# Two graph-attention layers on eight cores: last graph by halves of its nodes, b2 added to elu's result, late vectors later, score rows spread by DMA

**Profiler page.** How to read it: one execution, slowest core, us unless ns; L and a number is a source line. 1 busy time by engine, 2 the same in 40 slices (tenths; PEclk the granted TensorE clock), 3 DMA queues, 4 the chain that set the end, 5 groups by cost and what they waited for, 6 DMA issues and landing times. The chain is left out here.

```text
span 158.9 us, 3113 instructions; the slowest of 8 cores (157.6 to 158.9 us)
## 1 busy us (share of the span) xinstructions
PE 137.3 (86%) x896; PEld 120.8 (76%) x896; DVE 126.8 (80%) x436; ACT 100.7 (63%) x271; POOL 51.5 (32%) x63
## 2 busy tenths in 40 slices
PE   0749979897599999998979998999996999998882
PEld 0647557776498899997969997999985998876662
DVE  0338899999999999989769989938859958879731
ACT  1206569796728899997786985538921256658670
POOL 2101662799677305160220026000065111042110
PEclk9999999999999999999999999999999999999999
DMA  4998300000000000000000000000000000000122
GB/s 103 244 317 229 136 0 0 0 6 0 0 2 4 0 0 2 0 6 0 2 0 4 0 0 0 4 0 4 0 0 4 0 0 0 0 4 2 72 114 78
DMA packets 4220, 5.32 MB, mean 33 GB/s; under 512 B 334, under 2 KB 2668, under 8 KB 4204
## 3 DMA queue, kind: packets, MB, share of 16 engines
q1 hardware_dynamic: 4148, 5.12, 10.8%
q10 hardware_dynamic: 56, 0.01, 0.0%
HBM read 4.08 MB, written 1.05 MB: 32 GB/s over the span
## 5 line engine op out<-in xcount | busy, mean ns | idle before, releaser
L1345 PE MATMUL ps<-Wo_lo,cat_hi 128*128 128x258 f32 x64 | 18.6, 290 | 2.6 <-DVE cat_lo L1019 2.1
L898 ACT ACTIVATE work<-work,row_min_h 128x256 f32<-128x256 f32 x32 | 16.1, 510 | 4.6 <-DVE row_min_h L1176 4.4
L1176 DVE CUSTOM_DVE_ANT_0 work<-work,mask_first 128x256 f32<-128x256 f32 x40 | 17.6, 475 | 1.6 <-ACT work L890 1.6
L1345 PE MATMUL ps<-Wo_hi,cat_lo 128*128 128x258 f32 x64 | 18.1, 282 | 0.0
L1345 PE MATMUL ps<-Wo_hi,cat_hi 128*128 128x258 f32 x64 | 18.0, 282 | 0.0
L1403 PE MATMUL ps<-ident,work 128*128 128x128 f32 x96 | 15.5, 279 | 2.3 <-POOL work L799 0.8
L1202 DVE SCALAR_TENSOR_TENSOR work<-work,ps 128x512 f32<-128x512 f32 (+1 forms) x21 | 13.5, 655 | 4.2 <-POOL work L807 3.6
L807 POOL TENSOR_SCALAR work<-work 128x512 f32<-128x512 f32 x3 | 6.6, 2199 | 30.0 <-ACT work L925 30.0
L925 ACT ACTIVATE work<-ps 128x512 f32<-128x512 f32 (+1 forms) x21 | 11.8, 578 | 5.7 <-PE ps L1428 4.0
L890 ACT ACTIVATE work<-ps,fcol_heads 128x256 f32<-128x256 f32 x32 | 13.3, 483 | 3.0 <-PE ps L1393 3.0
L1403 PEld LDWEIGHTS ps<-ident,work 128*128 128x128 f32 x96 | 10.9, 140 | 5.3 <-POOL work L799 1.9
(11 more groups left out here) (149 smaller groups left out, 402.6 us busy)
## 6 DMA issues: line engine op xcount, KB each, us to landing
x_in<-in_x SPq DMA_DIRECT2D x4, 256.0 KB, 7.9
work<-in_L_gnn_W_heads SPq DMA_DIRECT2D x2, 512.0 KB, 6.7
work<-in_L_gnn_W_out SPq DMA_DIRECT2D x3, 256.0 KB, 7.9
out<-x SPq DMA_DIRECT2D x3, 256.0 KB, 2.0
adj_sb<-in_adj SPq DMA_DIRECT2D x1, 256.0 KB, 8.6
x<-in_L_gnn_W_out SPq DMA_DIRECT2D x1, 256.0 KB, 9.5
Wu<-in_L_gnn_w SPq DMA_DIRECT2D x1, 256.0 KB, 7.9
Wd<-in_L_gnn_w SPq DMA_DIRECT2D x1, 256.0 KB, 8.6
```

The costliest lines, as they stand in the source:

```text
L898: nc.scalar.activation(probs[n][:, m, :], probs[n][:, m, :], ACT.Exp, scale=-1.0, bias=row_min[n][:, m:m + 1], accum_out=row_sum[n][:, m:m ...
L1176: nc.vector.tensor_tensor_reduce(probs[n][:, m, :], probs[n][:, m, :], mask[:, m, :], -1.0, 3e38, ALU.add, ALU.min, row_min[n][:, m:m + 1] ...
L1345: ins = nc.tensor.matmul(out_ap, l, r, start=first and i == 0, stop=final and i == 2)
```

**Old kernel.**

| what | value |
|---|---|
| time, median of 3 runs (range) | 160.47 us (160.14 to 169.17) |
| the profiled execution's own time | 160.68 us |
| its span on the slowest core | 158.9 us (all cores 157.6 to 158.9) |
| TensorE (PE) busy | 137.3 us, 86% |
| VectorE (DVE) busy | 126.8 us, 80% |
| ScalarE (ACT) busy | 100.7 us, 63% |
| GpSimd (POOL) busy | 51.5 us, 32% |
| granted TensorE clock | 1.00 of full speed on the slowest core |
| a store of 256 KB, issue to landing | 2.0 us |
| `keep_clock` near the end (L1339), in the chain that ended last | 0.89 us |

**Computes.**

```python
h = relu(layernorm(x))
# L0: 4 heads, then one merging unit, then a feed-forward block
Wh = h @ W[head];  e = leaky(Wh@a1 + (Wh@a2).T, 0.01);  e = where(adj > 0, e, -1e9)
cat = concat(elu(softmax(e) @ Wh))            # 4 heads x 256 columns
out = elu(the same attention on cat, with W_out and a_out)
y = relu(out @ w1 + b1) @ w2 + b2 + out
x = x + layernorm(y) * gamma + beta
# L1: one unit of 128 columns, slope 0.2
h = relu(layernorm(x));  h2 = h @ W_last
x = x + concat(softmax(scores) @ h2, h2)
```

**Patch.**

- Graph 3's late steps (merging unit after its exp, feed-forward, both norms, last unit) are steps of their own for nodes 0 to 127 (`m0`) and 128 to 255 (`m1`), each with its own place in the order; some `m1` steps go to another engine than `m0`. The store of graph 3 is by such halves. Graph 0's first norm, its transposition and relu are halved too.
- `mean_neg` is gone: norms subtract the mean itself.
- b2 is transposed with the late vectors and added to elu's result (two ScalarE operations per graph, in graph 0 two VectorE ones); `ffn_down`'s two products with ones and GpSimd's `split_b2` are gone.
- `turn_b` and `keep_late` stand behind graph 0's `norm_x`, `turn_x` and three of its products. `keep_clock` stands first.
- For graphs 1 to 3 one step `rows` transposes the four heads' columns together into 4 partitions, a copy takes them to SBUF, one DMA to DRAM, and four DMAs read a row each back onto 128 partitions; `scores` reads SBUF.
- The order tables and PSUM places are new; GpSimd has no `scale` or `clip` any more, its `o_hi` count is 3 instead of 1.

The tables, cut (numbers: place in the engine's order for graphs 0 to 3):

```diff
 TENSOR
-    "turn_b": (4,),
+    "turn_b": (13,),
-    "turn_x": (7, 14, 37, 46),
+    "turn_x m1": (7, None, None, None),
+    "turn_x m0": (8, None, None, None),
+    "turn_x": (None, 12, 29, 52),
-    "row h1": (15, 36, 50, 80),
+    "row h1": (17, None, None, None),
+    "rows": (None, 25, 40, 63),
-    "keep_clock 0": (135,),
+    "keep_clock 0": (0,),
 VECTOR
-    "keep_late": (4,),
-    "norm_x": (5, 17, None, 71),
+    "norm_x m0": (7, None, None, None),
+    "norm_x m1": (9, None, None, None),
+    "keep_late": (27,),
+SYNC = {
+    "rows_out": (None, 0, 5, 10),
+    "spread 1": (None, 1, 9, 14),
...
+    "store m0": (None, None, None, 18),
+    "store m1": (None, None, None, 19),
+}
```

```diff
+            def rows_out(g):
...
+                sp.dma_start(rows_outside[g % 2], head_rows[g % 2][:]).then_inc(rows_stored[g % 2], 16)
+
+            def spread(g, h):
...
+                sp.dma_start(head_spread[g % 2][:, h, :], rows_outside[g % 2, h:h + 1, :].to_broadcast([P, N])).then_inc(spread_done[h][g % 2], 16)
...
+            def rows(g):
...
+                for m in range(M):
+                    last = nc.tensor.transpose(bank("rows", g)[0:H, m * P:(m + 1) * P], fcol_heads[g % 2][:, m, H:2 * H], ident[:])
...
+            def add_b2(g, m=None):
...
+                for k in range(K):
+                    last = nc.scalar.activation(elu_b2[:, k, nodes(m)], elu_from("merge")[:, k, nodes(m)], ACT.Identity,
+                                                bias=b2_col[:, k:k + 1])
...
-                for m in range(M):
-                    nc.tensor.matmul(to[m], ones_rows[:], b2_split[:], start=False, stop=False, skip_group_check=True)
...
-                nc.vector.tensor_scalar(mean_neg[n][:], moments[n][:, :, 0], -1.0, None, ALU.mult)
```

More of the change, by code:

```diff
@@ L61 @@
[L61 to L74, removed]
@@ L135 @@
[L135 to L144, removed]
+    "whole_x m0": (4, None, None, None),
+    "whole_keep 0 0": (5,),
+    "w_hi 1 0": (6,),
@@ L145 @@
+    "turn_hi last": (170, 175, 181, None),
+    "x1_keep m0": (None, None, None, 177),
+    "turn_hi last m0": (None, None, None, 184),
+    "turn_hi last m1": (None, None, None, 185),
 }
@@ new lines @@
+    "whole 1 1": (6,),
+    "turn_x": (None, 5, 3, 7),
+    "turn_b": (4,),
+    "fcol": (1, None, None, None),
+    "row h2": (1, None, None, None),
+    "row h3": (6, None, None, None),
+    "row h1": (3, None, None, None),
+    "row h0": (5, None, None, None),
+    "values 5": (None, 2, 4, 0),
+    "values 2": (None, 1, 3, 7),
+    "spread_b 0": (3,),
+    "values 0": (None, 6, 6, 4),
+    "values 1": (None, 5, 3, 3),
+    "whole 1 0": (2,),
+    "rows": (None, 3, 3, 7),
+    "turn h2": (1, 0, 5, 4),
@@ new lines @@
+    "values 3": (None, 4, 4, 6),
+    "turn h3": (2, 4, 0, 4),
+    "values 4": (None, 0, 5, 0),
+    "attend h2": (1, 1, 7, 6),
+    "turn h0": (2, 6, 4, 4),
+    "turn h1": (5, 2, 5, 7),
+    "attend h3": (7, 4, 0, 4),
+    "attend h0": (0, 6, 2, 6),
+    "attend h1": (5, 2, 1, 0),
+    "spread_b 1": (1,),
+    "merge 1": (7, 2, 0, 0),
+    "merge 0": (1, 7, 5, 4),
+    "row merge": (1, 7, 0, 0),
+    "turn merge": (5, 2, 0, None),
+    "attend merge": (7, 7, 0, None),
+    "ffn_up": (4, 7, 4, None),
@@ new lines @@
+    "ffn_down": (1, 6, 7, None),
+    "spread_b 2": (2,),
+    "turn_x1": (6, 4, 0, None),
+    "last_values 0": (6, 7, 5, 0),
+    "last_values 1": (0, 4, 0, 5),
+    "row last": (0, 4, 0, 5),
+    "turn merge m0": (None, None, None, 6),
+    "turn merge m1": (None, None, None, 5),
+    "attend merge m0": (None, None, None, 6),
+    "attend merge m1": (None, None, None, 5),
+    "turn last": (0, 6, 7, None),
+    "ffn_up m0": (None, None, None, 6),
+    "ffn_up m1": (None, None, None, 5),
+    "ffn_down m0": (None, None, None, 7),
@@ new lines, in build_gat @@
+        rows_made, rows_kept = done("pe rows"), done("act rows_keep", "dve rows_keep")
+        rows_stored = [sem(f"rows_stored{i}") for i in range(2)]
+        spread_done = [[sem(f"spread_done{h}{i}") for i in range(2)] for h in range(H)]
+        ln_chain = done("dve stats", "dve aggregate", "dve var_eps")
+        ln_rstd = done("pool rsqrt")
+        x_loaded = [sem(f"x_loaded{g}") for g in range(NB)]
+        xn_done, x1n_done = done("dve norm_x", per=M), done("dve norm_x1", per=M)
+        hT_turned, hT_hi, hT_lo = done("pe turn_x", per=M), done("act x_hi"), done("dve x_lo")
@@ L656, in elu_to, with nodes, whole_or_half, halves_of @@
             return [t[:, K * UNITS[n].head:K * (UNITS[n].head + 1), :] for t in cat]
-        def halves(n, g):
-            if n == "merge" and g in FINE:
-                return [(slice(k * N, (k + 1) * N), 1) for k in range(K)]
-            return [(slice(0, K * N), K)]
-        def attended_part(n, g, part, share):
-            return bank(f"attend {n}", g) if share == K else half_banks(f"attend {n}", g, N)[part.start // N]
+        def nodes(m):
+            return slice(0, N) if m is None else slice(m * P, (m + 1) * P)
+        def whole_or_half(of, name, g, m):
+            return of.all(name, g) if m is None else [of.half(name, g, m)]
+        def halves_of(m):
+            return range(M) if m is None else (m,)
+        def attended_in(n, g, m):
+            src = bank(f"attend {n}", g) if m is None else bank(f"attend {n} m{m}", g)[:, 0:N]
+            return src.rearrange("p (k n) -> p k n", k=K)
+        def up_in(g, m):
+            src = bank("ffn_up", g) if m is None else bank(f"ffn_up m{m}", g)[:, 0:N]
+            return src.rearrange("p (k n) -> p k n", k=K)
         def graph_rows(tensor, g):
@@ L712, in _, with rounds @@
-            sp.wait_ge(stored, 16 * (NB + 1))
+            def rounds(g):
+                return sum(1 for of in BY_DMA if of <= g and of % 2 == g % 2)
+            def rows_out(g):
+                if g - 2 in BY_DMA:
+                    for h in range(H):
+                        sp.wait_ge(spread_done[h][g % 2], 16 * rounds(g - 2))
+                for reached in rows_kept.all("rows_keep", g):
+                    sp.wait_ge(*reached)
+                sp.dma_start(rows_outside[g % 2], head_rows[g % 2][:]).then_inc(rows_stored[g % 2], 16)
@@ new lines, in spread, with store @@
+            def spread(g, h):
+                if g - 2 in BY_DMA:
+                    sp.wait_ge(*scored.whole(f"scores h{h}", g - 2))
+                sp.wait_ge(rows_stored[g % 2], 16 * rounds(g))
+                sp.dma_start(head_spread[g % 2][:, h, :], rows_outside[g % 2, h:h + 1, :].to_broadcast([P, N])).then_inc(spread_done[h][g % 2], 16)
+            def store(g, m=None):
+                for reached in result_right.all("second_half", g) + whole_or_half(result_left, "last_result", g, m):
+                    sp.wait_ge(*reached)
+                rows = slice(0, M) if m is None else slice(m, m + 1)
+                sp.dma_start(graph_rows(out, g)[:, rows, :], x1[g][:, rows, :]).then_inc(stored, 16)
@@ L787, in second_half @@
             def second_half(g):
-                pool.wait_ge(*every(last_kept, last_kept_at, g))
-                pool.wait_ge(*after(x1_done, g, per=M))
+                for reached in last_kept.every([f"last_keep {m}" for m in range(M)], g) + x1_done.all("make_x1", g):
+                    pool.wait_ge(*reached)
                 nc.gpsimd.tensor_tensor(x1[g][:, :, O1:D], last_vals[g % 2][:, :, 0:O1], x1[g][:, :, O1:D],
-                                        ALU.add).then_inc(result_right[g], 1)
@@ L883, in scores, with rows_keep @@
+            def rows_keep(g):
+                if g - 2 in BY_DMA:
+                    act.wait_ge(rows_stored[g % 2], 16)
+                act.wait_ge(*rows_made.whole("rows", g))
+                hi_copy(head_rows[g % 2][:], bank("rows", g)[0:H, 0:N], rows_kept)
             def scores(g, n):
-                act.wait_ge(*after(turned[n], g, back=1, per=M))
                 u = UNITS[n]
                 col = fcol_heads[g % 2] if n in HEADS else fcol_one[n][g % 2]
-                act.wait_ge(*after(scored[n], g, per=1 + M, i=1))
+                if g > 0:
+                    for reached in turned.all(f"turn {n}", g - 1):
+                        act.wait_ge(*reached)
+                if n in HEADS and g in BY_DMA:
+                    act.wait_ge(fcol_kept, max(fcol_at[name, g] for name in WITH_FOLDS))
+                    act.wait_ge(spread_done[u.head][g % 2], 16 * sum(1 for of in BY_DMA if of <= g and of % 2 == g % 2))
+                    src = head_spread[g % 2][:, u.head, :]
+                else:
+                    act.wait_ge(*rowed.whole(f"row {n}", g))
+                    src = bank(f"row {n}", g)[:, 0:N]
@@ L969, in turn_x1 @@
-            def turn_x1(g):
-                act.wait_ge(*every(last_made, last_made_at, g, back=1))
-                if g in FINE:
-                    for m in range(M):
-                        act.wait_ge(*after(h1T_turned, g, per=M, i=m + 1))
```

(112 more changed lines are left out.)

1435 lines of the change are left out of this document (737 added, 698 removed).

**Outcome.** Faster: a run takes 7.9% less time than it did.

The kernel after takes 148.06 us (median of 4 runs; 147.74 us the lowest) where the kernel before takes 160.89 us in the same comparison. The ratio is 0.921 with a 95% interval of 0.915 to 0.927, so 12.7 us are gone, where 8 us had been forecast. In some executions of these kernels two or four cores of one die run at a granted clock near 0.82 and take some per cent longer; ratios leave those executions out.

What follows compares the result with a forecast made beforehand. The prediction took no one engine to bound the kernel: VectorE, then TensorE is full, with chains of waits at start and end. 160.5 - 3.0 (start) - 3.0 (middle) - 2.0 (end) = 152.5 us, range 148.5 to 156.5.

Steps and rivals of the forecast that it cites:

- The step that failed: Middle: 3.0 us gained, since VectorE bounds a good part of it and loses only the small mean_neg operations.
- The removed TensorE work: Middle, graphs 1 to 3's row transposes and the b2 products: 4.9 us come off TensorE, after six added transposes.
- The start: Graph 0's norm_x, with keep_late behind it, begins near 6.7 us instead of 10.48; 3.0 of 3.8 us counted.
- The end: Last stretch: one half's norm, transposition and product run beside the other's; 2.0 us, including filler products leaving the chain.
- The slower side: Scores of graphs 1 to 3: three exposed DMA round trips add 12 us, giving 164.5; held unlikely, slower given 0.03.

**Why the prediction was wrong.**

The direction was right, and faster by over 2% was given 0.90. The size wasn't: 148.06 us lies 0.4 us under the range of 148.5 to 156.5, and 12.7 us were gained, not 8.

**The main cause.** TensorE stopped waiting for other engines in the middle of the kernel. Between the first of the heads' value products and the last merging product it had been idle for 8.2 us of 102.6; after the change it is idle for 1.0 us of 94.2. The new orders, the PSUM places and the new division among the engines do this together. Shown: with spare TensorE work in the place of what was removed, the late vectors first and the last graph uncut, but the new tables kept, TensorE had as much work in that stretch as before (94.06 and 94.40 us), began it at about the same time (24.3 and 24.6 us on the slowest cores), and needed 94.3 us where it had needed 102.6. The spare work waits for nothing, so a check with real steps counts too: with the score rows of two graphs back on TensorE the kernel took 151.6 us, 3.5 more, and TensorE was idle for 2.3 us of the stretch. So the rows by DMA of two graphs, which also free room in PSUM, account for 1.4 of the 7.2 us of idle time that went; those of the third were not put back, and the tables hold most of the rest. Not split: the old division alone in the new orders costs 8.8 us and brings the stretch back to 102.1 us by the median of the cores, in part at a lower clock; the new division alone, in the old orders, took 172.8 us in a single execution, 12 us more than the kernel before. In both, the moved steps stood at places that weren't tuned for them, so neither part's own worth is known, and the PSUM places were never changed alone.

**What the waits were.** Of 8.1 us before, 3.9 led back to GpSimd: two TensorE waits (1.57 and 0.99 us) for VectorE steps that had themselves waited for GpSimd's clip, of 2.2 us on average, and 1.3 us on its scale and split. GpSimd has no scale or clip any more. Another wait, 1.77 us, stood behind two small VectorE operations that took 2.1 us in the kernel before and 0.3 us after.

**The step that failed.** The prediction counted 3.0 us for the middle: 4.9 us of TensorE work leave, but VectorE bounds a good part of the stretch and loses only the small `mean_neg` operations. It gave nothing to the new tables. It had read that VectorE was full from 42 to 60 us and TensorE from 60 to 80, but didn't ask whether the 48 steps that change their engine and the new orders would end the alternation. Measured, the middle gave 8.3 us. VectorE lost more than `mean_neg` as well: its busy time in the stretch fell by 6.9 us, from 91.3 to 84.4. Most of that is no work that left: 58 operations that both kernels have (40 of the mask, 16 that fold weights by the late vectors, and the two small ones) took 28.8 us before and 22.5 after, over the whole span. The tables were treated as the form of the change, and they were most of its content. The Trainium skill, Perfetto Trace Analysis, section Optimization Strategy, says that where the most contended engine changes over time, interleaving those regimes may help; the trace agrees: over the middle VectorE went from 91.3 of 102.6 us busy to 84.4 of 94.2, ScalarE from 72.5 to 83.5, and TensorE from 92% to 99%.

**The removed TensorE work.** 4.9 us were read from busy times of groups of matmuls, of which 3.0 were counted. Neither the price nor the share is settled. 24 transposes and 8 products as spare work raised TensorE's busy time by 2.8 us in the middle and 0.4 us behind it, the middle by 2.05 and the kernel by 2.7, so they cost less than the 6.0 us that their groups read. The real row steps of two graphs, standing among other work, cost 0.18 us a transpose, which is near the group's 0.17. That the 3.0 comes out about right is partly luck: the real share that reaches the end is more than half where TensorE is nearly full, and it was argued from VectorE. The Trainium skill, Perfetto Trace Analysis, section Identifying the Most-Contended Engine, warns that TensorE's busy share is no good measure of nearness to the limit because pipelined instructions look smaller in a trace. No run here measures that; the group of spare work missed the other way, reading larger than what it added.

**The start.** 3.0 us of the 3.8 that VectorE idled for the late vectors were counted. With them put first again the kernel took 2.7 us more. That step was right, and for the reason given: the heads' weights, which land near 7.6 us, are the next limit.

**The end.** 2.0 us were counted for halves by nodes and for the filler products leaving. The stretch after the last merging product went from 31.7 to 31.0 us, 0.7. The halves work: with the last graph uncut the kernel took 153.5 us, 5.4 more. But the kernel before had a cut too, by output columns and by nodes, and the prediction credited the new cut with what the old one had mostly earned. TensorE's work in that stretch fell by 1.3 us, and its idle time rose from 5.4 to 6.0 us.

**The slower side.** Two DMAs in a row per graph, if exposed, were to make 164.5 us. Each spread took 3.0 us to land and ScalarE waited 0.0 us for them (0.1 us on another core).

**What to carry to other kernels.**

When a change replaces the order tables of in-order engines, price the waits of the limiting engine between two events that both kernels have, not only the instructions that come or go: the idle time in such a stretch is what a better order can give. Don't judge an order or a division by itself: with the new orders and the old division the stretch took 102.1 us by the median of the cores, against 102.6 before, and the new division alone made the kernel 12 us slower, while together they are its main gain. And compare a new cut with the cut that was there, not with none.

**What the hardware showed.**

VectorE's operations can become much longer beside GpSimd's. In the kernel before a cast of 128x16 elements took 1.03 us and a subtraction of the same size 1.10 us; each ended within 0.1 us of a GpSimd operation that had started before it. In the kernel after they take 0.16 and 0.17 us. The 16 operations that fold weights by the late vectors took 9.1 us in all before and 6.1 after, the longest 1.51 us where the usual one takes 0.42. With the old division in the new orders the 40 mask operations are back at 17.9 us, where the kernel after has 16.0. That GpSimd makes them longer is read from this coincidence; no run changed it alone.

TensorE's clock can fall at the start, in either kernel. In the kernel after, on core 2, TensorE was busy for 2.77 of 4 us from 14 to 18 us, and then the granted clock was 0.50 for 6 us (us, busy us as above, clock):

```profile
14.00:18.00 4.00, 2.77 (x14) 1.54 (x12) 3.54 (x12) 2.67 (x6) 1.94 (x2) 0.98 0.74 220
18.00:24.00 6.00, 5.64 (x24) 5.58 (x24) 4.56 (x20) 3.71 (x10) 3.51 (x4) 0.50 0.01 3
```

That is 1.2 instead of 2.4 GHz; the row transposes of graph 0 take a mean of 424 ns there and 275 on core 3, whose clock stayed at 1.00. The Trainium skill, TensorE: Matmul & The Clock Gate, section What's actually happening, has these two levels and ties the lower one to an engine that was idle. The trace agrees in part: the fall follows gaps, but core 3 was busy for only 2.41 of the same 4 us and kept 1.00, so these rows don't tell when a gap costs the clock. It cost about 2 us: core 2 was 0.9 us behind core 3 when the transposes of graph 1's input began, at 16.37 and 15.43 us, and 3.0 us behind at the end of the last merging product. The kernel's time doesn't show it, since core 1, with its clock at 1.00 but its weights later, spanned 146.1 us too. The kernel before has such falls as well: on three of its cores the clock was 0.50 from 11 to 13 us.

With the old division in the new orders the clock was 0.83 between 40 and 60 us as well, and TensorE's work in the middle took 97.59 us, 4.3 more than in the kernel after; how much of that the clock made wasn't measured by itself.
